# Second pass boundary without TensorE transposes; GpSimd copies diagonal blocks and adds the bias

## The diff under test

In pass 1 the units of the last two groups are reordered: banks 0 and 1 of both groups come first, then banks 2 to 7 of group 6 and of group 7. Banks 0 and 1 are so complete twelve units before the pass ends, and all eight banks are turned by VectorE; the eight transposes on TensorE and the two copies on ScalarE at this boundary are gone. Banks 0 and 1 have a batch of DMAs of their own. In all three batches the four blocks that stay on their partitions are copied by GpSimd, so that a batch has 12 DMAs in place of 16. The eight bias additions go from VectorE to GpSimd, which now waits for each power's end before it goes on. Other lines move the same calls to other places in the loops.

```diff
-    MOVES = QUADS * QUADS
+    MOVES = QUADS * (QUADS - 1)
+    order_1 = [(g, k) for g in range(GROUPS - 2) for k in range(BANKS)]
+    order_1 += [(g, k) for g in (GROUPS - 2, GROUPS - 1) for k in range(TURNED)]
+    order_1 += [(g, k) for g in (GROUPS - 2, GROUPS - 1) for k in range(TURNED, BANKS)]
+    ends_1 = [PASS + order_1.index((GROUPS - 1, k)) for k in range(BANKS)]
...
-                    for a in range(QUADS):
-                        sp.dma_start(moved[a * BLOCK:(a + 1) * BLOCK, q].rearrange("p z m r -> p (z m r)"),
+                    for a in [a for a in range(QUADS) if a != q]:
+                        sp.dma_start(target[a * BLOCK:(a + 1) * BLOCK, q].rearrange("p z m r -> p (z m r)"),
...
+                if u == 2 * PASS:
+                    sp.wait_ge(blocks_turned, MOVED + TURNED)
+                    sp.wait_ge(bank_read, BANKS)
+                    move_blocks(TURNED, range(0, HALF))
+                if u == 2 * PASS + 1:
+                    move_blocks(TURNED, range(HALF, QUADS))
...
                 if G >= STATS:
-                    act.wait_ge(products_done, (G - STATS + 1) * BANKS)
+                    act.wait_ge(products_done, products_with(G - STATS))
...
-            bank_products(PASS + LAST)
-            for k in range(1, TURNED + 1):
-                bank_products(PASS + LAST + k, between=lambda: turn(BANKS + k - 1))
-            for u in range(PASS + LAST + TURNED + 1, ends[0] + 1):
+            for u in range(PASS, ends[0] + 1):
                 bank_products(u)
...
+            def copy_blocks(batch, banks):
+                source, target = block_batch(banks)
+                for q in range(QUADS):
+                    rows = slice(q * BLOCK, (q + 1) * BLOCK)
+                    pool.tensor_copy(target[rows, q].rearrange("p z m r -> p (z m r)"),
+                                     source[rows, q].rearrange("p z m r -> p (z m r)")).then_inc(blocks_copied, 1)
+                    pool.wait_ge(blocks_copied, batch * QUADS + q + 1)
...
+            def add_bias(g):
+                pool.wait_ge(normed, g + 1)
+                rows = nodes[:, tiles_of(g), :]
+                pool.tensor_tensor(rows, rows, bias_row[:, :].unsqueeze(1).broadcast_to([P, GROUP, C]),
+                                   ALU.add).then_inc(bias_added, 1)
+                pool.wait_ge(bias_added, g + 1)
...
+                if u == PASS + LAST - BANKS:
+                    read_spectrum(GROUPS - 1)
+                if u == PASS + LAST - 5:
+                    stat_low_part(2 * GROUPS - 1)
+                for k in range(BANKS):
+                    if u == ends_1[k] + LOWS:
+                        turn_blocks(1, k)
+                if u == 2 * PASS - 2:
+                    add_residual(0)
+                    dve.wait_ge(bank_read, BANKS + 1)
+                    dve.wait_ge(d_inv_ready, 1)
+                    row_stats(0).then_inc(var_ready, 1)
...
-                if u % BANKS == (6 if g < 3 else 5) and g < GROUPS:
-                    add_bias(h)
...
-            add_bias(GROUPS - 1)
```

More of the change, by code:

```diff
@@ L92, in loaded_count, with products_with @@
         return 16 * sum(loads(v) > p for v in range(u % RAWS, u + 1, RAWS))
+    def products_with(G):
+        pas, g = divmod(G, GROUPS)
+        return PASS + 1 + max(order_1.index((g, k)) for k in range(BANKS)) if pas == 1 else (G + 1) * BANKS
     def through(u, p=None):
@@ L112, in spectral_gcn_kernel @@
         scaled = sb("scaled", [P, GROUP, C])
-        evac = [sb(f"evac{s}", [P, BANK]) for s in range(EVACS)]
+        evac = sb("evac", [P, EVACS, BANK])
         blocks = sb("blocks", [P, QUADS, MOVED, GROUP, BLOCK])
-        moved = sb("moved", [P, QUADS, MOVED, GROUP, BLOCK])
+        moved = sb("moved", [P, MOVED * BANK])
         identity = sb("identity", [P, P])
@@ L160, in spectral_gcn_kernel @@
         blocks_moved = sem("blocks_moved")
+        blocks_copied = sem("blocks_copied")
         row_step = sem("row_step")
@@ L189, in turn_number, with by_quads, block_batch @@
         def turn_number(c):
-            pas, k = divmod(c, BANKS)
-            return pas * TURNED + k
+            return c if c < TURNED else c - 2 * BANKS + TURNED
         def evac_of(c):
-            return evac[turn_number(c) % EVACS]
+            return evac[:, turn_number(c) % EVACS, :]
+        def by_quads(ap, banks):
+            return ap.rearrange("p (q z m r) -> p q z m r", q=QUADS, z=banks, m=GROUP)
+        def block_batch(banks):
+            source = blocks if banks == MOVED else by_quads(evac[:, 0:banks, :].rearrange("p z n -> p (z n)"), banks)
+            return source, by_quads(moved[:, 0:banks * BANK], banks)
         def spectrum(g):
             if g == 1:
-                return evac[TURNED].rearrange("p (m c) -> p m c", m=GROUP)
+                return evac[:, TURNED, :].rearrange("p (m c) -> p m c", m=GROUP)
             return scaled[:, :, :]
@@ L223, in load @@
                 else:
-                    row = s if pas == 1 else order[s][0] * BANKS + order[s][1]
+                    g, k = (order_1 if pas == 1 else order)[s]
+                    row = g * BANKS + k
                     source = adj_t[row * P:(row + 1) * P, :]
@@ L228, in load, with move_blocks @@
                     sp.dma_start(raw[u % RAWS][:, cols], source[:, cols]).then_inc(raw_loaded[u % RAWS][p], 16)
[L230 to L233, removed]
+            def move_blocks(banks, quads):
+                source, target = block_batch(banks)
                 for q in quads:
-                    for a in range(QUADS):
-                        sp.dma_start(moved[a * BLOCK:(a + 1) * BLOCK, q].rearrange("p z m r -> p (z m r)"),
-                                     blocks[q * BLOCK:(q + 1) * BLOCK, a].rearrange("p z m r -> p (z m r)"))\
+                    for a in [a for a in range(QUADS) if a != q]:
+                        sp.dma_start(target[a * BLOCK:(a + 1) * BLOCK, q].rearrange("p z m r -> p (z m r)"),
+                                     source[q * BLOCK:(q + 1) * BLOCK, a].rearrange("p z m r -> p (z m r)"))\
                             .then_inc(blocks_moved, 16)
@@ L247, in _ @@
                     sp.dma_start(small_sb[:, :], small).then_inc(small_loaded, 16)
[L248 to L251, removed]
+                if u == PASS + RAWS + 2:
+                    sp.wait_ge(blocks_turned, MOVED)
+                    move_blocks(MOVED, range(0, HALF))
+                if u == PASS + RAWS + 3:
+                    move_blocks(MOVED, range(HALF, QUADS))
+                if u == 2 * PASS:
[4 more added lines that the diff above has]
+                    move_blocks(TURNED, range(HALF, QUADS))
+                if u == 2 * PASS + RAWS + 5:
+                    sp.wait_ge(blocks_turned, MOVED + BANKS)
+                    sp.wait_ge(bank_read, BANKS + TURNED)
+                    move_blocks(MOVED, range(0, HALF))
+                if u == 2 * PASS + RAWS + 6:
+                    move_blocks(MOVED, range(HALF, QUADS))
                 load(u)
@@ L306, in evacuate @@
                     act.wait_ge(products_done, ends[k] + 1)
-                elif pas == 1:
-                    act.wait_ge(products_done, PASS + LAST + k + 1)
                 else:
@@ L363, in _ @@
             stat_high_part(GROUPS + 1)
-            for u in range(PASS + 2, PASS + LAST + HIGHS):
+            for u in range(PASS + 2, 2 * PASS + HIGHS):
                 split_high(u)
[L366 to L372, removed]
+                g = (u - PASS) // BANKS + 1
+                if u % BANKS == 5 and 1 < g < GROUPS - 1:
+                    stat_high_part(GROUPS + g)
+                if u == PASS + LAST - 4:
+                    stat_high_part(2 * GROUPS - 1)
+                if u == 2 * PASS + 1:
                     scale(0)
-                if k == 5:
+                if u == 2 * PASS + 3:
                     normalise(0).then_inc(normed, 1)
-                split_high(PASS + LAST + HIGHS + k)
             for u in range(2 * PASS + HIGHS, ends[0] + HIGHS):
@@ L453, in bank_products @@
                 pas, s = divmod(u, PASS)
-                g, k = order[s] if pas == 2 else divmod(s, BANKS)
+                g, k = order[s] if pas == 2 else order_1[s]
                 G = pas * GROUPS + g
@@ L457, in bank_products @@
                     pe.wait_ge(stat_ready, G + 1)
-                if g == 0 and k >= TURNED:
-                    pe.wait_ge(blocks_turned, (pas - 1) * MOVED + k - TURNED + 1)
+                if g == 0 and pas == 2:
+                    pe.wait_ge(blocks_turned, MOVED + k + 1)
+                elif g == 0 and k >= TURNED:
+                    pe.wait_ge(blocks_turned, k - TURNED + 1)
                 elif g == 0:
-                    pe.wait_ge(bank_read, (pas - 1) * BANKS + k + 1)
+                    pe.wait_ge(bank_read, k + 1)
                 s_high, s_low = stat_high[G % STATS], stat_low[G % STATS]
@@ L535, in _ @@
                     turn(k - 2)
-            for u in range(PASS, PASS + LAST):
```

(81 more changed lines are left out.)

## The program it belongs to

```python
x_spec = einsum('nk,nc->kc', adj, x)               # pass 0
coefs = exp(-evals * clip(t, 1e-8))[:, None]
x = layernorm(x + einsum('nk,kc->nc', adj, coefs * x_spec))    # pass 1
d = where(isinf(rowsum ** -0.5), 0, rowsum ** -0.5)
h = (d[:, None] * adj * d[None, :]) @ x            # pass 2
x = layernorm(x + h @ W.T + b)
```

## Baseline

| what | value |
|---|---|
| time, median of three | 549.48 us |
| profiled execution, its own time | 549.3 us |
| its span | 547.5 us |
| TensorE matmul busy | 535.6 us (98%) |
| VectorE busy | 508.7 us (93%) |
| ScalarE busy | 438.9 us (80%) |
| GpSimd busy | 50.7 us (9%) |
| chain that ended last | PE 92%, DVE 5%, the rest 3% |
| granted TensorE clock | 0.998 |

### Its profile

One profiled execution on the slowest core, in us unless ns is written; L12 is line 12 of the kernel. 1 busy time (PEld: TensorE's weight loads), 2 busy tenths in 40 slices (PEclk: granted clock), 3 DMA queues, 4 the chain that ended last, 5 costly groups with the idle time before them and its releaser, 6 DMA issues.

```text
span 547.5 us, 6668 instructions
## 1 busy us (share of the span) xinstructions
PE 535.6 (98%) x2396; PEld 442.7 (81%) x2396; DVE 508.7 (93%) x550; ACT 438.9 (80%) x536; POOL 50.7 (9%) x26
## 2 busy tenths in 40 slices
PE   6999999999999999999999999999999999999995
PEld 4788888888888888888888888888888888888884
DVE  5999988898899887999999998998999999999997
ACT  6999988778776856877777777959889798889664
POOL 0000000000000000220000000220220220220353
PEclk9999999999999999999999999999999999999999
DMA  8999999999999999999999999999999999999312
GB/s 335 417 421 419 418 420 419 418 420 422 418 420 421 402 249 418 420 422 421 422 420 422 421 422 421 421 365 294 420 419 422 417 414 393 384 388 411 157 61 94
DMA packets 32961, 209.26 MB, mean 382 GB/s; under 512 B 4000, under 2 KB 4896, under 8 KB 8736
## 3 DMA queue, kind: packets, MB, share of 16 engines
q1 hardware_dynamic: 32208, 207.59, 94.2%
q10 hardware_dynamic: 720, 1.25, 0.6%
HBM read 203.57 MB, written 2.10 MB: 376 GB/s over the span
## 4 chain that ended last, share of the span: by engine, by line
PE 92%; DVE 5%; DMA 1%; issue 1%; ACT 1%; POOL 0%; POOLq 0%; DVEq 0%; ACTq 0%
PE bank L476 20%; PE bank L467 20%; PE bank L470 20%; PE bank L425 11%; PE bank L434 10%; PE bank L430 10%; DVE low L594 2%; DVE nodes L675 1%; DVE stats L649 1%; DMA nodes<-in_x_dram 1%; DVE moments L652 0%; POOL rstd L571 0%; PE bank L526 0%; ACT high L284 0%; PE bank L449 0%
## 5 line engine op out<-in xcount | busy, mean ns | idle before, releaser
L594 DVE TENSOR_TENSOR low<-raw,high 128x2048 fp32r<-128x2048 f32 (+1 forms) x264 | 441.0, 1707 | 27.6 <-ACT high L280 14.1
L284 ACT ACTIVATE high<-raw 128x2048 fp32r<-128x2048 f32 x128 | 240.9, 1910 | 41.6 <-DMA raw<-in_adj_t_dram 32.9
L280 ACT ACTIVATE high<-raw 128x512 fp32r<-128x512 f32 (+1 forms) x136 | 136.2, 1003 | 23.6 <-DMA raw<-in_adj_dram 23.4
L476 PE MATMUL bank<-low,stat_high 128*128 128x512 f32 x508 | 136.9, 391 | 0.0
L467 PE MATMUL bank<-high,stat_low 128*128 128x512 f32 x508 | 135.9, 389 | 0.0
L470 PE MATMUL bank<-high,stat_high 128*128 128x512 f32 x508 | 135.8, 389 | 0.0
L467 PEld LDWEIGHTS bank<-high,stat_low 128*128 128x128 f32 x508 | 95.3, 188 | 20.0
L470 PEld LDWEIGHTS bank<-high,stat_high 128*128 128x128 f32 x508 | 95.3, 188 | 19.9
L476 PEld LDWEIGHTS bank<-low,stat_high 128*128 128x128 f32 x508 | 94.6, 188 | 19.5 <-DVE low L594 0.4
L425 PE MATMUL bank<-high,stat_high 128*128 128x512 f32 x248 | 79.0, 393 | 5.6 <-ACT high L280 5.6
L434 PE MATMUL bank<-low,stat_high 128*128 128x512 f32 x248 | 78.9, 393 | 0.0
(11 more groups left out here) (68 smaller groups left out, 135.8 us busy)
## 6 DMA issues: line engine op xcount, KB each, us to landing
raw<-in_adj_t_dram SPq DMA_DIRECT2D x128, 1024.0 KB, 11.7
raw<-in_adj_dram SPq DMA_DIRECT2D x61, 1024.0 KB, 14.1
moved<-blocks SPq DMA_DIRECT2D x32, 96.0 KB, 5.4
nodes<-in_x_dram SPq DMA_DIRECT2D x7, 256.0 KB, 14.4
out_dram<-nodes SPq DMA_DIRECT2D x7, 256.0 KB, 2.0
raw<-in_adj_dram SPq DMA_DIRECT2D x3, 512.0 KB, 8.1
raw<-in_adj_dram SPq DMA_DIRECT2D x2, 256.0 KB, 3.7
raw<-in_adj_dram ACTq DMA_DIRECT2D x2, 256.0 KB, 5.4
```

The source lines that it names most:

```text
L280: act.activation(high[u % HIGHS][:, cols], raw[u % RAWS][:, cols], ACT.Copy, accum_out=row_parts[:, tile:tile + 1, h * HALF_BANKS + p])\
L284: act.activation(high[u % HIGHS][:, cols], raw[u % RAWS][:, cols], ACT.Copy)\
L476: mm = pe.matmul(psum[k][:, :], s_high[:, m, :], a_low[:, cols], start=False, stop=(g == GROUPS - 1 and m == GROUP - 1))
L594: dve.tensor_tensor(low[u % LOWS][:, cols], raw[u % RAWS][:, cols], high[u % HIGHS][:, cols].bitcast(fp32), ALU.subtract).then_inc(low_rea ...
```

## Timing with the edit

Run time went up by 0.9%.

The changed kernel takes 555.36 us (median of five runs, 553.62 to 555.93), the kernel before 549.48 us beside it: a ratio of 1.009 with a 95% interval of 1.0062 to 1.0119, so 5 to 6 us slower. The profiled execution took 554.72 us, with a span of 552.9 us against 547.5 us.

The account below looks back on a forecast made before the run. The prediction took TensorE to set the pace at the second boundary, with VectorE and ScalarE ahead in their buffers. From 549.5 us it took 0.9 (turns), 0.1 (matmuls beside them) and 0.2 (first boundary): 548.3 us, range 546.8 to 550.0.

Parts of the forecast that it names:

- TensorE alone sets the pace: Second boundary: TensorE's matmuls follow without a gap; shortening its stream shortens the kernel, relieving only VectorE or ScalarE does not.
- The 19.93 of 20 us: Late in pass 2: VectorE is busy 19.93 of 20 us, yet TensorE is full there too.
- the closing chain: End of kernel: VectorE's chain from TensorE's products at 509.71 to the low half at 513.09 moves with TensorE alone, length unchanged.
- the two turns hold TensorE for 0.44 us each: Second boundary: removing two turns of four transposes saves 0.88 us, and slower matmuls beside them perhaps 0.1 us.
- fewer DMAs in a batch shrink the wait at the first boundary by 0.2 us: First boundary: the 0.4 us wait for a low half may shrink with 12 DMAs, not 16; half counted, 0.2 us.
- the moved work finds its inputs several units ahead: Two more block transposes, earlier statistics and reordered units have inputs several units of about 2.7 us ahead; no new stall.
- the bias addition, leaving VectorE, buys slack: VectorE loses eight bias additions of 0.685 us, 5.5 us; with TensorE full too, this buys slack and no time.
- the rival that the prediction named: GpSimd's copies and additions hold VectorE up; eight additions cost 16 us, about half the difference hidden; near 554 us, slower 0.10.

Follow-up runs that it names:

- the new boundary alone: Changed kernel with GpSimd's two new jobs taken back: 16 DMAs a batch, bias on VectorE, reordered units and missing TensorE turns kept; 554.77 us, ratio 1.0093.

## Looking back

### Why the prediction was wrong

The forecast was 548.3 us, 1.2 us off the kernel's time, because two TensorE turns would go and VectorE's work had slack. The time rose to 555.36 us.

**The main cause.** From the second boundary on VectorE has no slack, and the change makes it late, by two things. The larger, by the times of the kernels that have only one of them, is the added batch of small DMAs at the end of pass 1, which moves the blocks of banks 0 and 1; TensorE used to turn these banks in place. VectorE then waits for moved blocks, for those of this batch or, where the batch sets the load queue back, of the next. The kernel before with only such a batch of 16 DMAs added, its data unused, took 554.63 us, 1.0087 times its time (1.0055 to 1.0119); the change as a whole costs 1.009. With the new boundary but without GpSimd's new jobs, and with banks 0 and 1 read from PSUM, the kernel took 551.17 us without that batch and 555.51 us with it. The second is GpSimd's work: its copies and bias additions alone, in the kernel before, made 552.22 us, 1.0038 times (1.0013 to 1.0062). In the one trace of the changed kernel the wait for this batch is 2.02 us and GpSimd's share some 2.8 us. The changed kernel with only its batch taken out was not run, so how the loss divides in it rests on that trace.

**That TensorE alone sets the pace, VectorE running ahead in its buffers.** This is the step that failed first. VectorE was as critical as TensorE: in the kernel before, from the addition of bank 2 to the residual at the second boundary (382.40 us) to the addition that begins the last layer, that of bank 0 (510.52 us), it is busy for 126.93 of 128.10 us; this way takes 128.1 to 128.9 us in all eleven traces, and the end follows 37.0 to 37.4 us later. The 19.93 of 20 us for which VectorE was busy late in pass 2 said so, and so did the closing chain: VectorE came free for its last low half at the moment when ScalarE's high half was ready. The chain of waits names one releaser, and its share of 92% TensorE hid a second stream that was level with it. Late VectorE shows as stalls of TensorE, 8.2 us in sum with a last one of 2.1 us for ScalarE; the end moved 5.4 us.

**That the two turns hold TensorE for 0.44 us each.** The size is sound: in the changed kernel the weight loads run on at 0.91 us a group of four through that stretch. But the shorter TensorE stream did not show in the time: without the turns, without GpSimd's work and without the batch the kernel still took 551.17 us.

**That fewer DMAs in a batch shrink the wait at the first boundary by 0.2 us.** They did not: three waits, 0.81 us in sum, stand against one of 0.41 us. GpSimd's copies are the likely reason: low halves that began during one took 2.91 us in place of 2.29 us, and of the eleven traces only the three of kernels with these copies have the three waits.

**That the moved work finds its inputs several units ahead, so that no stall is new.** The wait for the moved blocks was put at nothing without a price. Twelve DMAs of 32 KB were issued from 327.9 us on, among loads of 1 MB, and landed after a median of 9.4 us. So the residual of bank 0 began at 345.50 us, where the kernel before, reading PSUM, began at 341.29 us: 2.0 us of that are the wait, 2.2 us its later place in VectorE's order, most of which is made up behind it.

**That the bias addition, leaving VectorE, buys slack.** It bought none. GpSimd's addition lasts 1.3 to 2.8 us, and most instructions of VectorE with two inputs in SBUF that began in that time were held: the statistics' low half took 1.58 us in place of 0.68 us. Seven instructions were 5.9 us longer in sum, against 5.5 us saved. This was the rival that the prediction named, at near 554 us and within a chance of 0.10 for a slower kernel. Its mechanism was right, its price of some 5 us too high: GpSimd's two jobs alone cost 2 to 3 us. That 554 us lies close to the 555.36 us measured is luck, as the batch of DMAs is no part of it.

The Trainium skill's page "SBUF — State Buffer", section "Who interferes with whom", states that a VectorE instruction with two SBUF inputs contends with a GpSimd instruction that reads SBUF, and that the order of issue decides which of the two is blocked. The traces agree for GpSimd's additions and copies: a 128x4 multiplication of two SBUF tiles went from 0.15 to 1.06 us beside a bias addition. Beside the power of 128x4, low halves that began 2.0 us into its 2.9 us kept their 2.28 us. No VectorE instruction with one SBUF input began beside an addition or a copy, so these runs do not show that such a one is spared.

**The sum, by the traces.** At the residual of bank 2 VectorE is 4.5 us late (386.87 against 382.40). 2.0 us are the wait for moved blocks. 2.0 us are GpSimd's copies and bias: in the kernel before with these alone the way from the first residual to this one grew from 41.11 to 43.09 us, and in the changed kernel it is 41.37 us against 39.4 us in three kernels with the same later places and without GpSimd's jobs. 0.5 us is the rest, later places among it. From there to the layer of bank 0 comes 0.8 us more, as in the kernel with GpSimd's jobs alone, and 0.1 us behind it: 5.4 us, the difference of the spans. The medians don't add up over kernels (5.5 us for the new boundary alone and 3.0 us for GpSimd's jobs alone, 5.9 us together): GpSimd's copies take four DMAs out of each batch, and with 16 the wait for moved blocks was 3.7 to 4.0 us.

**What stays open.** How late the DMAs land differs from execution to execution (549.54 to 557.21 us for the kernel before with the batch), and one profile shows one of them. Why 1.4 to 2.1 us remain without the batch, the order of units and the two more transposes among the candidates, is not settled.

### What to carry to other kernels

When two engines are both full, count the second one's stream as critical: find an instruction near the end that starts straight after its predecessor and compare its start in both traces. A batch of small DMAs can cost the loads around it more than its bytes (here 0.5 MB moved, and 1.1 MB less carried in 10 us), so price a new batch in a full queue by what the queue loses and by who waits for it or for the next batch, not by its size. Before work goes to GpSimd, look at which instructions of VectorE with two SBUF inputs will run beside it: here 5.5 us taken off VectorE came back as 5.9 us.

### What the runs showed of the hardware

- Sixteen DMAs of 32 KB (32 partitions of 1 KB) among 1 MB loads brought the rate over 10 us from 420 to 313 GB/s, with the DMA engines full in both. In that trace the loads issued in the following 19 us still landed 4 us later than before (12.4 against 8.4 us); in the changed kernel, with twelve, they did not (8.3 us).
- SyncE's queue takes about 0.6 us to issue one such DMA, 4.96 us for eight, so the batch also holds the next load back.
- GpSimd's copy of 32x768 float32 took 2.77 us as a median and one of 32x256 took 2.32 us: a third of the data at five sixths of the time, in copies that may have waited for VectorE.
- A VectorE instruction with two SBUF inputs that began during a GpSimd copy or bias addition was 0.1 to 0.9 us longer (low half 2.91 in place of 2.29 us, 128x4 multiplication 1.06 in place of 0.15 us), but for one that began in the last 0.1 us of an addition. Beside GpSimd's power of 128x4 low halves kept their length.
